# Dequantising the FFN weights beside the retention rows, and a layer norm on ScalarE

## The chip, the cores and the metric

One core of a Trainium2 chip runs the whole kernel. The metric is the device time of one execution in microseconds (us). TensorE (PE in the profile) multiplies matrices; its weight loads have a line of their own (PEld). VectorE (DVE), ScalarE (ACT) and GpSimd (POOL) do elementwise work; SyncE (SP) issues all DMAs. The engines run their own instruction streams in order and meet at semaphores.

## The reference

Eight batch rows of 512 tokens, 512 wide, in float32. Per row: a multi-scale retention with 8 heads, x + out product and layer norm; a cross attention on 64 context tokens, sum and layer norm; an FFN with 2048 hidden channels, sum and layer norm. The FFN weights come as 4-bit numbers with a scale for each block of 64 inputs and a LoRA of rank 16:

```python
def dequant4bit(q, scale):
    return (q.astype(jnp.float32) - 7.5) * jnp.repeat(scale, BLOCK, axis=1)
w = dequant4bit(q, scale) + lora          # for w_up and for w_down
# retention of a row
q, k = _xpos_rotary(q, k, s)
scores = einsum(q, k) * decay ; ret = einsum(scores, v)
ret = group_norm(ret) ; y = mish(x @ wg.T) * ret @ wo.T
```

## The kernel before, in words

Each operand of a large product is split into a hi and a lo part (F32R), and `split3` (lines 388 and 1024) makes a product of three matmuls: hi*hi, lo*hi, hi*lo.

Phase one, `retention_phase` (from line 252), is software-pipelined over rows. Each engine runs `part(b, ret, proj, more)`: part(-1) only projects row 0; part(b) for b = 0 to 6 does the retention of row b and the projections of row b+1; part(7) only the retention of row 7. Within a part, TensorE runs four head pairs (scores, `project_qk`, `head_stats`, `retention`), then a list of items in a fixed order, `then_order` (lines 48 to 60): G0 to G3 (gate projection, `project_gate`), V0 to V3 (`project_v`), ST3 (statistics of the last pair), T0 to T7 (transposes of q and k); then the out product in four chunks, `project_out`, with `chunk_state` between them, and the scores of the next row's first pair. G, V and ST items share two PSUM banks, `pas`, in turn by their place in `pass_order` (lines 43 to 46): `pass_bank` (line 430) waits until ScalarE has read the item two before (semaphore `pas_read`). VectorE turns the gate's tanh into mish in `finish_gate` (line 757), a reciprocal and a product; row statistics, `layer_norm` (line 795) and the normalisation stand at the end of a part on VectorE, the power -0.5 on POOL.

The weights are dequantised by class `Prep` (lines 159 to 248) in 16 pieces of 128x512 for up and 16 for down. A piece is a LoRA matmul into PSUM (`products`), q times scale (line 232) and the LoRA sum (line 236) on VectorE, a hi copy on ScalarE (line 241) and a lo part on POOL (line 247); SP loads q and two scale rows per piece (lines 188 and 190). The 16 up pieces stand in part(7) of phase one, which has no projections. They are written over the retention weights, in `w1_h` and `w1_l`. The 16 down pieces stand in the first part of phase two, beside the cross attention of the first FFN row.

Phase two, `ffn_rows` (line 910), runs the FFN of row b beside the cross attention of row b+1; its first part has only a cross attention. The host rotates the batch so that the row whose retention came last is the first of phase two, and stays in `x_tok`. The others pass through DRAM (`x1s`).

Of the kernel before, what the change touches and what calls it, by code (L numbers as in the profile page):

```python
# [37 lines left out]
R = 16  # L38
# [4 lines left out]
PASS_PROJ = [("G", p) for p in range(NP)] + [("V", c) for c in range(NC)]  # L43
# [4 lines left out]
THEN_BOTH = [("G", 0), ("V", 0), ("ST", 3), ("T", 0), ("T", 1), ("G", 1), ("T", 2), ("V", 1), ("T", 3), ("G", 2),  # L48
             ("T", 4), ("V", 2), ("T", 5), ("G", 3), ("T", 6), ("V", 3), ("T", 7)]
THEN_PROJ = [("G", 3), ("V", 0), ("T", 0), ("T", 1), ("V", 1), ("T", 2), ("T", 3), ("V", 2), ("T", 4), ("T", 5),  # L50
             ("V", 3), ("T", 6), ("T", 7)]
# [42 lines left out]

def stacked(a, rows, total):
# [27 lines left out]
def decoder_kernel(nc, xT, x, ctxT, ctx_in, mask, wqkT, wvgT, woT, gnw, gnb, qup, sup, bup, aup, bupl,  # L123
                   qdn, sdn, bdn, adn, bdnl, tab, consts, out, x1s):


    with nc.sbuf_tensor("w1_h", [P, NK, FF], F32R) as w1_h, nc.sbuf_tensor("w1_l", [P, NK, FF], F32R) as w1_l, \
            nc.sbuf_tensor("x_tok", [P, NC, D], F32) as x_tok:
        retention_phase(nc, w1_h, w1_l, x_tok, xT, x, wqkT, wvgT, woT, gnw, gnb, tab, consts, x1s, qup, sup, aup,
                        bupl)  # L130
        ffn_rows(nc, w1_h, w1_l, x_tok, ctxT, ctx_in, mask, bup, qdn, sdn, bdn, adn, bdnl, consts, x1s, out)
# [9 lines left out]
PIECES_BEFORE_PAIR, PIECES_AT_PAIR, PIECES_AT_NORM, PIECES_AT_OUT = [0, 2, 2, 2], [2, 1, 1, 1], 2, [1, 1, 1, 0]  # L141

PIECES_BESIDE = {7: 3, 8: 3, 9: 1, 10: 1, 11: 1, 12: 1, 13: 2}
PIECES_AHEAD = 4
# [3 lines left out]
def up_piece(n, qup, sup, w_h, w_l):  # L148

    k, f = divmod(n, FF // 512)  # L150
    cols = slice(f * 512, (f + 1) * 512)
    return qup[k * P:(k + 1) * P, cols], sup[2 * k:2 * k + 2, cols], f * 512, k * P, w_h[:, k, cols], w_l[:, k, cols]


def down_piece(t, qdn, sdn, w_h, w_l):
    return qdn[t * P:(t + 1) * P, :], sdn[2 * t:2 * t + 2, :], 0, t * P, w_h[:, t, :], w_l[:, t, :]


class Prep:


    def __init__(self, nc, sem, name, pieces, q, s, w, raw, st, lora, source, piece):
        self.nc, self.pieces, self.q, self.s, self.w, self.raw, self.st = nc, pieces, q, s, w, raw, st
        self.lora, self.source, self.piece = lora, source, piece
        self.small_in, self.q_in = sem(f"{name}_small_in"), [sem(f"{name}_q_in{i}") for i in range(len(q))]
        (self.st_hi, self.st_lo, self.lora_done, self.deq_done, self.w_done, self.hi_done, self.lo_done) = (
            sem(f"{name}_{x}") for x in ("st_hi", "st_lo", "lora_done", "deq_done", "w_done", "hi_done", "lo_done"))
        self.at = {x: 0 for x in ("load", "pe", "dve", "act", "pool")}

    def next(self, who, count):  # L170

        first = self.at[who]
        self.at[who] += count
        assert self.at[who] <= self.pieces
        return range(first, first + count)

    def load_small(self, eng):
        for dst, src in zip(self.raw, self.source):
            rows, cols = src.shape
            eng.dma_start(dst[0:rows, 0:cols], src).then_inc(self.small_in, 16)  # L180

    def load(self, eng, count):
        slots = len(self.q)
        for n in self.next("load", count):
            if n >= slots:
                eng.wait_ge(self.deq_done, n - slots + 1)
            q, scales = self.piece(n)[0:2]
            eng.dma_start(self.q[n % slots], q).then_inc(self.q_in[n % slots], 16)
            for i in range(P // QB):
                eng.dma_start(self.s[n % slots][i * QB:(i + 1) * QB, :],  # L190
                              scales[i:i + 1, :].to_broadcast([QB, 512])).then_inc(self.q_in[n % slots], 16)

    def split_small(self, act):

        act.wait_ge(self.small_in, 32)
        for dst, src, of in zip(self.st, self.raw, self.source):
            rows, cols = of.shape
            self.nc.scalar.activation(dst[0:rows, 0:cols], src[0:rows, 0:cols], ACT.Copy).then_inc(self.st_hi, 1)

    def split_small_lo(self, pool):  # L200

        for n, at in enumerate((L_AT[2], L_AT[1])):
            pool.wait_ge(self.st_hi, n + 1)
            part = (slice(at, at + R), slice(0, self.source[n].shape[1]))
            self.nc.gpsimd.tensor_tensor(self.st[n][part], self.raw[n][part], self.st[n][part].bitcast(F32),
                                         ALU.subtract).then_inc(self.st_lo, 1)
            pool.wait_ge(self.st_lo, n + 1)

    def products(self, pe, count):
        for n in self.next("pe", count):  # L210
            if n == 0:
                pe.wait_ge(self.st_hi, 2)
                pe.wait_ge(self.st_lo, 2)
            banks = len(self.lora)
            if n >= banks:
                pe.wait_ge(self.w_done, n - banks + 1)
            _, _, cols, a, _, _ = self.piece(n)
            b_st, a_st = self.st
            self.nc.tensor.matmul(self.lora[n % banks], a_st[0:LK, a:a + P], b_st[0:LK, cols:cols + 512],
                                  start=True, stop=True).then_inc(self.lora_done, 1)  # L220

    def dequantise(self, dve, count):
        for n in self.next("dve", count):
            slots, banks = len(self.q), len(self.lora)
            if n == 0:
                dve.wait_ge(self.st_hi, 2)
                dve.wait_ge(self.st_lo, 2)
            w = self.w[n % len(self.w)]
            dve.wait_ge(self.q_in[n % slots], 16 * 3 * (n // slots + 1))
            if n >= len(self.w):  # L230
                dve.wait_ge(self.lo_done, n - len(self.w) + 1)
            self.nc.vector.scalar_tensor_tensor(w, self.q[n % slots], -7.5, self.s[n % slots],  # L232
                                                ALU.add, ALU.mult).then_inc(self.deq_done, 1)
            dve.wait_ge(self.deq_done, n + 1)
            dve.wait_ge(self.lora_done, n + 1)
            self.nc.vector.tensor_tensor(w, w, self.lora[n % banks], ALU.add).then_inc(self.w_done, 1)

    def hi_parts(self, act, count):
        for n in self.next("act", count):
            act.wait_ge(self.w_done, n + 1)  # L240
            self.nc.scalar.activation(self.piece(n)[4], self.w[n % len(self.w)], ACT.Copy).then_inc(self.hi_done, 1)

    def lo_parts(self, pool, count):
        for n in self.next("pool", count):
            pool.wait_ge(self.hi_done, n + 1)
            hi, lo = self.piece(n)[4:6]
            self.nc.gpsimd.tensor_tensor(lo, self.w[n % len(self.w)], hi.bitcast(F32),
                                         ALU.subtract).then_inc(self.lo_done, 1)
# [3 lines left out]
def retention_phase(nc, w1_h, w1_l, x_tok, xT, x, wqkT, wvgT, woT, gnw, gnb, tab, consts, x1s, qup, sup, aup,  # L252
                    bupl):
    with ExitStack() as stack:
# [6 lines left out]
        def sem(name):  # L261
# [16 lines left out]
        a_raw, a_st = sb("a_raw", [LK, D]), sb("a_st", [LK, D], F32R)  # L278
# [11 lines left out]
        ln_mv, ln_ve, ln_rs = sb("ln_mv", [P, NC, 2]), sb("ln_ve", [P, NC]), sb("ln_rs", [P, NC])  # L290

# [24 lines left out]
        act_link, dve_link, pool_link = sem("act_link"), sem("dve_link"), sem("pool_link")  # L316


        raw = qk_tok[:, :, :, :, :].rearrange("p c a h d -> p (c a h d)")
# [67 lines left out]
        def _(pe):  # L387
# [155 lines left out]
            def part(b, ret, proj, more):  # L543
# [36 lines left out]
                for c in range(NC):  # L580
                    if ret:
                        project_out(b, c)
# [846 lines left out]
```

## Time and profile before

| | us |
|---|---|
| median of 3 runs (lowest to highest) | 1488.75 (1488.38 to 1489.47) |
| profiled execution | 1487.14 |
| its span, first to last instruction | 1485.4 |
| TensorE busy | 1424.7 (96%) |
| VectorE busy | 823.4 (55%) |
| ScalarE busy | 395.5 (27%) |
| POOL busy | 232.3 (16%) |

The mean granted TensorE clock is 0.968 of full speed. A busy share is an average over stages with different limits. Matmuls are pipelined, so that a row's duration is longer than the distance to the next start. A row of the timeline gives the start, the duration, the engine, the line, the operation and the tiles (out<-in); behind it, in brackets, the idle time before it and what ended that.

### The profile page before, as it was taken

Reading aid. Unit: us, or ns where it says so; the run is one execution under the profiler, and the core shown is the slowest. Engines: PE = TensorE matmul, PEld = TensorE weight load, DVE = VectorE, ACT = ScalarE, POOL = GpSimd, SP = SyncE. Lnnn points to the kernel's source line nnn. Section 1 sums busy time; section 2 is a strip of 40 time slices with the busy share of each in tenths; the row PEclk is TensorE's granted clock in tenths of the full one; section 3 lists DMA queues with packets and bytes.
Section 4 is the critical chain, followed back from the end, with each engine's and each line's share of the span. In section 5 each row is a group of like instructions: output and inputs, shape, how many; then the busy total and the mean of one; then the engine's idle time right before and its main releaser. Section 6 shows DMA issues by size and latency. Waiting matters only on the chain.

```text
span 1485.4 us, 19707 instructions
## 1 busy us (share of the span) xinstructions
PE 1424.7 (96%) x7360; PEld 1169.3 (79%) x7360; DVE 823.4 (55%) x1512; ACT 395.5 (27%) x676; POOL 232.3 (16%) x199
## 2 busy tenths in 40 slices
PE   8999999999999998665999999999999999999998
PEld 6788888888888887453888888888888888888886
DVE  5787878787878787959225234243252342432513
ACT  4322223232323232213222222222222222222221
POOL 3120202020202022336102001001020010010200
PEclk9999999999999999665999999999999999999999
DMA  6000101010111113646001002002010020020000
GB/s 240 29 1 32 54 31 53 31 53 35 50 32 53 36 44 91 180 113 180 29 1 40 28 0 67 0 0 67 0 39 28 0 67 0 0 67 0 28 1 29
DMA packets 40637, 67.95 MB, mean 46 GB/s; under 512 B 9184, under 2 KB 9312, under 8 KB 40448
## 3 DMA queue, kind: packets, MB, share of 16 engines
q1 hardware_dynamic: 40608, 67.56, 14.4%
q8 instruction: 18, 0.29, 0.1%
q14 instruction: 11, 0.09, 0.0%
HBM read 51.82 MB, written 15.73 MB: 45 GB/s over the span
## 4 chain that ended last, share of the span: by engine, by line
PE 53%; DVE 2%; issue 1%; DMA 0%; SPq 0%; ACT 0%; POOL 0%; POOLq 0%; DVEq 0%
PE pup L1025 8%; PE pup L1026 8%; PE pup L1027 8%; PE pdn L1025 8%; PE pdn L1027 8%; PE pdn L1026 8%; PE pxa L1046 2%; PE pxa L1076 1%; PE pxa L1038 1%; DVE w_new L232 1%; PE pxa L1066 0%; PE pxa L1067 0%; DMA mask_s<-in_mask 0%; DVE x_tok L1299 0%; PE pxa L1054 0%
## 5 line engine op out<-in xcount | busy, mean ns | idle before, releaser
L1214 DVE TENSOR_TENSOR hid_l<-hid,hid_h 128x512 fp32r<-128x512 f32 x128 | 94.9, 742 | 446.7 <-ACT hid_h L1174 446.5
L1173 ACT ACTIVATE hid<-pup,bup_s 128x512 f32<-128x512 f32 x128 | 88.1, 688 | 523.8 <-PE pup L1027 523.8
L1025 PE MATMUL pdn<-wd_h,hid_h 128*128 128x512 f32 x512 | 206.2, 403 | 0.0
L1025 PE MATMUL pup<-x_h,w_h 128*128 128x512 f32 x512 | 202.7, 396 | 0.0
L1026 PE MATMUL pup<-x_h,w_l 128*128 128x512 f32 x512 | 202.4, 395 | 0.0
L1026 PE MATMUL pdn<-wd_h,hid_l 128*128 128x512 f32 x512 | 202.3, 395 | 0.0
L1027 PE MATMUL pdn<-wd_l,hid_h 128*128 128x512 f32 x512 | 202.2, 395 | 0.0
L1027 PE MATMUL pup<-x_l,w_h 128*128 128x512 f32 x512 | 202.0, 395 | 0.0
L761 DVE RECIPROCAL sc_T<-sc_T 128x512 f32<-128x512 f32 x32 | 107.1, 3347 | 16.1 <-ACT sc_T L648 16.1
L1025 PEld LDWEIGHTS pup<-x_h,w_h 128*128 128x128 f32 x512 | 96.6, 189 | 22.7
L1027 PEld LDWEIGHTS pdn<-wd_l,hid_h 128*128 128x128 f32 x512 | 96.0, 187 | 23.3
L1027 PEld LDWEIGHTS pup<-x_l,w_h 128*128 128x128 f32 x512 | 96.5, 188 | 22.6
L1026 PEld LDWEIGHTS pup<-x_h,w_l 128*128 128x128 f32 x512 | 96.6, 189 | 22.1
L1025 PEld LDWEIGHTS pdn<-wd_h,hid_h 128*128 128x128 f32 x512 | 96.2, 188 | 21.5 <-DVE hid_l L1214 0.4
L1026 PEld LDWEIGHTS pdn<-wd_h,hid_l 128*128 128x128 f32 x512 | 96.2, 188 | 20.8
L389 PE MATMUL acc<-w_h,x_h 128*128 128x512 f32 x224 | 90.6, 404 | 1.2 <-DVE state L775 1.2
L390 PE MATMUL acc<-w_h,x_l 128*128 128x512 f32 x224 | 87.8, 392 | 0.0
L391 PE MATMUL acc<-w_l,x_h 128*128 128x512 f32 x224 | 87.3, 390 | 0.0
L1174 ACT ACTIVATE hid_h<-pup,bup_s 128x512 fp32r<-128x512 f32 x128 | 87.1, 681 | 0.0
L1370 POOL TENSOR_TENSOR ln_rs<-ln_ve,half 128x4 f32<-128x4 f32 x8 | 8.5, 1062 | 469.9 <-DVE ln_ve L1295 469.9
L617 ACT ACTIVATE hm<-pas 128x2 f32<-128x2 f32 x32 | 5.4, 170 | 228.7 <-PE pas L525 228.7
L878 POOL TENSOR_TENSOR rot_a<-rot_a,rot_b 128x512 f32<-128x512 f32 x32 | 41.1, 1285 | 97.6 <-DVE qk_tok L725 97.6
(197 smaller groups left out, 2500.2 us busy)
## 6 DMA issues: line engine op xcount, KB each, us to landing
x_tok<-in_x SPq DMA_DIRECT2D x8, 1024.0 KB, 5.3
out<-z_out SPq DMA_DIRECT2D x30, 256.0 KB, 2.1
x_raw<-in_xT SPq DMA_DIRECT2D x7, 1024.0 KB, 7.0
x_scratch<-x_tok SPq DMA_DIRECT2D x7, 1024.0 KB, 4.4
x_tok<-x_scratch SPq DMA_DIRECT2D x7, 1024.0 KB, 5.5
x_raw<-in_qup SPq DMA_DIRECT2D x16, 256.0 KB, 4.8
qk_tok<-in_sup SPq DMA_DIRECT2D x32, 128.0 KB, 5.1
x2b<-in_qdn SPq DMA_DIRECT2D x16, 256.0 KB, 4.0
```

The lines of the kernel that those rows point to most:

```text
L389: nc.tensor.matmul(dst, lh, rh, start=first, stop=False)
L390: nc.tensor.matmul(dst, ll, rh, start=False, stop=False)
L391: return nc.tensor.matmul(dst, lh, rl, start=False, stop=last)
L761: link(nc.vector.reciprocal(tmp, tmp))
L878: nc.gpsimd.tensor_tensor(rot_a[:, :, :, :], rot_a[:, :, :, :], rot_b[:, :, :, :], ALU.add).then_inc(pool_link, 1)
L1025: nc.tensor.matmul(dst, lh, rh, start=first, stop=False)
L1026: nc.tensor.matmul(dst, ll, rh, start=False, stop=False)
L1027: return nc.tensor.matmul(dst, lh, rl, start=False, stop=last)
L1046: last = nc.tensor.matmul(pxa[0][:, c * M:(c + 1) * M], x1_T[:, k, c * P:(c + 1) * P], ctx_T[:, k, :], start=(k == 0), stop=(k == NK - 1))
L1173: nc.scalar.activation(hid[:, f % 2, :], pup[f % 2][:, :], ACT.Relu, bias=bup_s[:, f:f + 1])
L1174: nc.scalar.activation(hid_h[:, f % NHID, :], pup[f % 2][:, :], ACT.Relu, bias=bup_s[:, f:f + 1]).then_inc(hid_done, 1)
L1214: return nc.vector.tensor_tensor(dst, a, hi.bitcast(F32), ALU.subtract)
```

## The change

The dequantisation moves out of part(7) and out of phase two into the parts -1 to 6 of phase one, in four turns per part, 32 in all: class `Stock` takes the place of `Prep`. Turn i of part b makes piece n = 4(b+1) + i. Its LoRA product L(i) becomes an item of the TensorE list in a `pas` bank; VectorE scales after a gate is finished; POOL adds the LoRA sum and makes the lo part; ScalarE copies the product out of PSUM, splits the next LoRA operand and makes the hi part. Hi and lo are stored in a DRAM scratch, `wsc`. All retention weights stay in place until part(7); then the up weights are loaded into `w1_h` and `w1_l`, and phase two loads the down weights at its start. There are four slots for scales and products (`pc_w`), one for q, for the raw LoRA operand, for its split and for the hi and lo parts. The normalisation of phase one's layer norm moves from VectorE to ScalarE as scale and bias, for which POOL makes one more small product; on SP the store of a row and the next load of `x_tok` move into the following part.

```diff
-PASS_BOTH = [("ST", 0), ("ST", 1), ("ST", 2), ("G", 0), ("V", 0), ("ST", 3), ("G", 1), ("V", 1), ("G", 2), ("V", 2),
-             ("G", 3), ("V", 3)]
+PASS_PROJ = [("G", 0), ("G", 1), ("G", 2), ("G", 3), ("V", 0), ("L", 0), ("V", 1), ("L", 1), ("V", 2), ("L", 2),
+             ("V", 3), ("L", 3)]
+PASS_BOTH = [("ST", 0), ("ST", 1), ("ST", 2), ("G", 0), ("V", 0), ("ST", 3), ("G", 1), ("V", 1), ("L", 0), ("G", 2),
+             ("V", 2), ("L", 1), ("G", 3), ("V", 3), ("L", 2), ("L", 3)]
+THEN_BOTH = [("G", 0), ("V", 0), ("ST", 3), ("T", 0), ("T", 1), ("G", 1), ("T", 2), ("V", 1), ("L", 0), ("T", 3),
+             ("G", 2), ("T", 4), ("V", 2), ("L", 1), ("T", 5), ("G", 3), ("T", 6), ("V", 3), ("L", 2), ("T", 7)]
+THEN_PROJ = [("G", 3), ("V", 0), ("L", 0), ("T", 0), ("T", 1), ("V", 1), ("L", 1), ("T", 2), ("T", 3), ("V", 2),
+             ("L", 2), ("T", 4), ("T", 5), ("V", 3), ("L", 3), ("T", 6), ("T", 7)]
...
+class Stock:
+    def load_q(self, sp, n):
+        wait(sp, self.scaled, n)
+        sp.dma_start(self.q[:, :], self.qs[n]).then_inc(self.q_in, 16)
+    def load_s(self, sp, n, slot):
+        wait(sp, self.lo_done, n - 3)
+        for r in range(P // QB):
+            sp.dma_start(self.w[r * QB:(r + 1) * QB, slot, :],
+                         self.ss[n, r:r + 1, :].to_broadcast([QB, 512])).then_inc(self.s_in[slot], 16)
+    def load_lora(self, sp, n):
+        wait(sp, self.st_lo, 2 * n)
+        sp.dma_start(self.l_raw[:, :], self.ls[n]).then_inc(self.l_in, 16)
+    def store(self, sp, n):
+        sp.wait_ge(self.lo_done, n + 1)
+        sp.dma_start(self.wsc[n].rearrange("a p c -> p a c"), self.hl[:, :, :].bitcast(F32)).then_inc(self.stored, 16)
+    def split_lora(self, act, n):
+        act.wait_ge(self.l_in, 16 * (n + 1))
+        self.nc.scalar.activation(self.l_st[:, :], self.l_raw[:, :], ACT.Copy).then_inc(self.st_hi, 1)
+    def split_lora_lo(self, pool, n):
+        pool.wait_ge(self.st_hi, n + 1)
+        for half, (at, cols) in enumerate(((L_AT[1], slice(0, P)), (L_AT[2], slice(P, P + 512)))):
+            rows = slice(at, at + R)
+            self.nc.gpsimd.tensor_tensor(self.l_st[rows, cols], self.l_raw[rows, cols],
+                                         self.l_st[rows, cols].bitcast(F32), ALU.subtract).then_inc(self.st_lo, 1)
+            pool.wait_ge(self.st_lo, 2 * n + half + 1)
+    def product(self, pe, n, bank):
+        pe.wait_ge(self.st_lo, 2 * (n + 1))
+        self.nc.tensor.matmul(bank[:, :], self.l_st[:, 0:P], self.l_st[:, P:P + 512],
+                              start=True, stop=True).then_inc(self.l_done, 1)
+    def read_product(self, act, n, bank, pas_read):
+        act.wait_ge(self.l_done, n + 1)
+        wait(act, self.summed, n)
+        self.nc.scalar.activation(self.l_sum[:, :], bank[:, :], ACT.Copy).then_inc(pas_read, 1)
+    def scale(self, dve, b, i):
+        n = self.at(b, i)
+        dve.wait_ge(self.q_in, 16 * (n + 1))
+        dve.wait_ge(self.s_in[i], 16 * 2 * (b + 2))
+        self.nc.vector.scalar_tensor_tensor(self.w[:, i, :], self.q[:, :], -7.5, self.w[:, i, :],
+                                            ALU.add, ALU.mult).then_inc(self.scaled, 1)
+    def add(self, pool, n, slot, pas_read, read):
+        pool.wait_ge(self.scaled, n + 1)
+        pool.wait_ge(pas_read, read)
+        w = self.w[:, slot, :]
+        self.nc.gpsimd.tensor_tensor(w, w, self.l_sum[:, :], ALU.add).then_inc(self.summed, 1)
+    def hi(self, act, n, slot):
+        act.wait_ge(self.summed, n + 1)
+        wait(act, self.stored, 16 * n)
+        self.nc.scalar.activation(self.hl[:, 0, :], self.w[:, slot, :], ACT.Copy).then_inc(self.hi_done, 1)
+    def lo(self, pool, n, slot):
+        pool.wait_ge(self.hi_done, n + 1)
+        self.nc.gpsimd.tensor_tensor(self.hl[:, 1, :], self.w[:, slot, :], self.hl[:, 0, :].bitcast(F32),
+                                     ALU.subtract).then_inc(self.lo_done, 1)
...
@@ SP, part(b, ret, proj, more)
+                def turn(i):
+                    n = stock.at(b, i)
+                    left = (NP if more else 0) + NP - 1 - i
+                    if left >= 1:
+                        stock.load_q(sp, n + 1)
+                    if left >= 3:
+                        stock.load_s(sp, n + 3, (i + 3) % NP)
+                    if not (first and i == 0):
+                        stock.store(sp, n - 1)
+                    if left >= 2:
+                        stock.load_lora(sp, n + 2)
...
+                if proj:
+                    for i in range(NP):
+                        turn(i)
+                else:
+                    sp.wait_ge(g_done, NP * B)
+                    sp.wait_ge(v_done, NC * B)
+                    sp.wait_ge(stock.stored, 16 * 2 * NF)
+                    for k in range(NK):
+                        for a, w in enumerate((w1_h, w1_l)):
+                            sp.dma_start(w[:, k, :].rearrange("p (f c) -> p f c", f=4).bitcast(F32),
+                                         wsc[4 * k:4 * k + 4, a].rearrange("f p c -> p f c")).then_inc(up_in, 16)
@@ PE
                     if ret:
                         project_out(b, c)
+                        if proj and c == 2:
+                            stage("L", 3)
@@ ACT
+                def turn(i, bank):
+                    n = stock.at(b, i)
+                    stock.read_product(act, n, bank, pas_read)
+                    if more or i < NP - 1:
+                        stock.split_lora(act, n + 1)
+                    if not (first and i == 0):
+                        stock.hi(act, n - 1, (i - 1) % NP)
...
+                if not proj:
+                    stock.hi(act, 2 * NF - 1, NP - 1)
...
+                if ret:
+                    if proj:
+                        stage("L", 3)
+                    act.wait_ge(lnrs_done, b + 1)
+                    for c in range(NC):
+                        last = nc.scalar.activation(x_tok[:, c, :], x_tok[:, c, :], ACT.Identity, bias=ln_nb[:, c:c + 1],
+                                                    scale=ln_rs[:, c:c + 1])
+                    last.then_inc(x1_done, 1)
@@ DVE
                     for p in range(1 if ret else 0, NP):
                         finish_gate(b + 1, p, link)
+                        stock.scale(dve, b, p - 1 if ret else p)
...
                 if ret:
                     layer_norm(b, link)
+                    if proj:
+                        stock.scale(dve, b, NP - 1)
@@ POOL
+                def turn(i):
+                    n = stock.at(b, i)
+                    if not (first and i == 0):
+                        stock.lo(pool, n - 1, (i - 1) % NP)
+                        pool.wait_ge(stock.lo_done, n)
+                    else:
+                        pool.wait_ge(rot_done, NC)
+                    if more or i < NP - 1:
+                        stock.split_lora_lo(pool, n + 1)
+                    stock.add(pool, n, i, pas_read, pass_base(b) + order.index(("L", i)) + 1)
...
+                if proj:
+                    for i in range(NP - 1 if ret else NP):
+                        turn(i)
                 if ret:
                     pool.wait_ge(lnve_done, b + 1)
...
+                    nc.gpsimd.tensor_tensor(ln_nb[:, :], ln_nm[:, :], ln_rs[:, :], ALU.mult).then_inc(lnrs_done, 1)
+                    if proj:
+                        turn(NP - 1)
@@ ffn_rows, SP: first part
+                        for f in range(0, NF, 4):
+                            for a, w in enumerate((wd_h, wd_l)):
+                                sp.dma_start(w[:, f:f + 4, :].bitcast(F32),
+                                             wsc[NF + f:NF + f + 4, a].rearrange("f p c -> p f c")).then_inc(wd_in[f // 4], 16)
```

## Rows read from the trace of the kernel before

**Rows 1.** The page, busy tenths of TensorE in 40 equal slices of the span.
```profile
PE   8999999999999998665999999999999999999998
```
**Rows 2.** Windows: us, busy per engine (instructions), granted clock, DMA share, GB/s.
```profile
62.00:580.00 518.00, 517.95 (x3176) 433.01 (x3176) 409.33 (x742) 145.33 (x278) 92.76 (x92) 1.00 0.11 39
580.00:648.00 68.00, 43.12 (x225) 32.58 (x224) 58.84 (x119) 13.78 (x24) 26.20 (x22) 0.70 0.56 151
648.00:698.00 50.00, 28.85 (x91) 20.40 (x92) 36.20 (x64) 13.07 (x20) 24.79 (x15) 0.50 0.80 207
```
**Rows 3.** Timeline of VectorE in the last row's retention.
```profile
597.39 0.69 DVE L729 BATCH_NORM_STATS2 bn<-pret 128x6 f32<-128x512 f32 x1
...
608.53 0.69 DVE L729 BATCH_NORM_STATS2 bn<-pret 128x6 f32<-128x512 f32 x1
...
629.41 0.69 DVE L683 TENSOR_TENSOR y_l<-y_t,y_h 128x512 fp32r<-128x512 f32 x1
...
642.24 0.69 DVE L783 TENSOR_TENSOR x_tok<-pret,x_tok 128x512 f32<-128x512 f32 x1
```
**Rows 4.** Groups by line: busy us, mean ns of one, idle before (POOL and ScalarE).
```profile
L905 POOL TENSOR_TENSOR ln_rs<-ln_ve,half 128x4 f32<-128x4 f32 x8 | 8.1, 1016 | 225.6 <-DVE ln_ve L801 225.6
L247 POOL TENSOR_TENSOR w_l<-qk_tok,w_h 128x512 fp32r<-128x512 f32 x16 | 20.8, 1302 | 28.3 <-ACT w_h L241 28.0
L205 POOL TENSOR_TENSOR a_st<-a_raw,a_st 16x512 fp32r<-16x512 f32 x1 | 1.3, 1287 | 0.1
L198 ACT ACTIVATE a_st<-a_raw 80x512 fp32r<-80x512 f32 x1 | 0.6, 627 | 0.0
```
**Rows 5.** Timeline of TensorE: first transpose and first up product of phase two.
```profile
650.02 3.84 PE L1038 MATMUL pxa<-ident_s,x_tok 128*128 128x128 f32 x16 [7.82 <-DMA ident_s<-in_consts]
...
698.22 0.78 PE L1025 MATMUL pup<-x_h,w_h 128*128 128x512 f32 x1
```
**Rows 6.** Timeline of one row: VectorE's gate 1, T5, ScalarE's read of V2, T7.
```profile
409.85 0.69 DVE L762 SCALAR_TENSOR_TENSOR gate<-sc_T,gate 128x512 f32<-128x512 f32 x1
...
411.13 0.60 PE L469 MATMUL psc<-cst,qk_tok 128*128 128x128 f32 x4
...
411.33 0.60 ACT L634 ACTIVATE v_tok<-pas 128x512 f32<-128x512 f32 x1 [0.44 <-PE pas L391]
...
417.54 0.60 PE L469 MATMUL psc<-cst,qk_tok 128*128 128x128 f32 x4
```
**Rows 7.** Timeline of TensorE: a LoRA product and its successor at full clock.
```profile
636.10 0.40 PE L219 MATMUL acc<-x_h,a_st 80*128 80x512 f32 x1
...
636.33 0.40 PE L389 MATMUL pret<-wo_h,y_h 128*128 128x512 f32 x1
```
**Rows 8.** Timeline of SP: the issue of one piece's q and scale loads.
```profile
612.12 0.33 SPq L188 DMA_DIRECT2D x_raw<-in_qup  x1
...
612.49 1.11 SPq L190 DMA_DIRECT2D qk_tok<-in_sup  x2
```
**Rows 9.** DMA issues: KB each, median us from issue to landing.
```profile
out<-z_out SPq DMA_DIRECT2D x30, 256.0 KB, 2.1
...
x_scratch<-x_tok SPq DMA_DIRECT2D x7, 1024.0 KB, 4.4
...
bdn_s<-in_bdnl SPq DMA_DIRECT2D x1, 160.0 KB, 2.6
```
**Rows 10.** One tile's instructions on VectorE: ns min/median/max, first and last start.
```profile
L744 DVE TENSOR_TENSOR ab<-ab,hm x32: 159/1274/1289, 79.1 to 627.0; 128x1 f32<-128x1 f32 x32
```
**Rows 11.** Timeline of part(-1): first reciprocal, T4 and T5, first qk of row 1.
```profile
41.77 3.34 DVE L761 RECIPROCAL sc_T<-sc_T 128x512 f32<-128x512 f32 x1
...
51.72 1.04 PE L469 MATMUL psc<-cst,qk_tok 128*128 128x128 f32 x8
...
62.05 0.47 PE L389 MATMUL acc<-w_h,x_h 128*128 128x512 f32 x1 [1.17 <-DVE state L775]
```
**Rows 12.** Windows, columns as in rows 2: the start of the last out product.
```profile
624.00:628.00 4.00, 4.00 (x10) 3.13 (x10) 1.92 (x5) 1.25 (x3) 1.79 (x2) 0.50 0.43 135
```

More of the change, by code:

```diff
@@ L159 @@
[L159 to L248, printed above, removed]
@@ L254, in retention_phase @@
+def retention_phase(nc, w1_h, w1_l, x_tok, xT, x, wqkT, wvgT, woT, gnw, gnb, tab, consts, x1s, qs, ss, ls, wsc,
+                    up_in):
     with ExitStack() as stack:
@@ L355, in _ @@
             sp.dma_start(v_tok[:, :, :], wvg[:, :, 0:D]).then_inc(wv_in, 16)
-            def part(b, ret, proj, more):
+            for n in range(NP - 1):
+                stock.load_s(sp, n, n)
+            stock.load_lora(sp, 0)
+            stock.load_q(sp, 0)
+            stock.load_lora(sp, 1)
+            def part(b, ret, proj, more):
+                first = isinstance(b, int) and b < 0
+                def turn(i):
[9 more added lines that the diff above has]
+                        stock.load_lora(sp, n + 2)
                 if more:
@@ L376, in part @@
-                if not proj:
-                    prep.load(sp, prep.pieces - len(prep.q))
-                if ret and proj:
-                    sp.wait_ge(x1_done, b + 1)
-                    sp.dma_start(x1s[b].rearrange("(c p) n -> p c n", p=P), x_tok[:, :, :]).then_inc(x1_out, 16)
-                    sp.wait_ge(x1_out, 16 * (b + 1))
-                if proj:
-                    sp.dma_start(x_tok[:, :, :], x[b + 1].rearrange("(c p) n -> p c n", p=P)).then_inc(xtok_in, 16)
-            run(sp, part)
+                if not proj:
+                    stock.store(sp, 2 * NF - 1)
@@ L386, in _ @@
+            part(-1, False, True, True)
+            part(0, True, True, True)
+            with sp.Fori(1, B - 2) as b:
+                part(b, True, True, True)
+            part(B - 2, True, True, False)
+            part(B - 1, True, False, False)
         @block.tensor
@@ L552, in stage @@
                         head_stats(b, n, bank)
+                    elif what == "L":
+                        stock.product(pe, stock.at(b, n), bank)
                     elif what == "V":
@@ L631, in stage @@
                         read_stats(b, i, bank)
+                    elif what == "L":
+                        turn(i, bank)
                     elif what == "V":
@@ L666, in part @@
                         norm_pair(b, NP - 1)
-                if not proj:
-                    prep.hi_parts(act, PIECES_AT_NORM + sum(PIECES_AT_OUT))
                 if more:
@@ L889, in part @@
             def part(b, ret, proj, more):
+                order = pass_order(ret, proj)
+                first = isinstance(b, int) and b < 0
+                def turn(i):
[8 more added lines that the diff above has]
+                    stock.add(pool, n, i, pas_read, pass_base(b) + order.index(("L", i)) + 1)
+                if first:
+                    pool.wait_ge(first_xlo, NK)
+                    stock.split_lora_lo(pool, 0)
+                if not proj:
+                    stock.lo(pool, 2 * NF - 1, NP - 1)
                 for p in range(NP):
@@ L1142, in part @@
                         down(b, f - 1)
-                    else:
-                        prep.products(pe, PIECES_BESIDE.get(f, 0))
-                if not ffn:
-                    prep.products(pe, PIECES_AHEAD)
                 for k in range(NK):
@@ L1198, in part @@
                     beside(f)
-                    if not ffn:
-                        prep.hi_parts(act, PIECES_BESIDE.get(f, 0))
                 if xattn:
@@ L1362, in _ @@
         def _(pool):
-            prep.split_small_lo(pool)
             pool.wait_ge(init, 1)
```

195 lines of the change are left out of this document (66 added, 129 removed).

## The prediction

> **What bounds the kernel now.** I read the page's slices first: TensorE is busy nine tenths or more nearly everywhere, with one dip between the two phases [rows 1]. A table of windows sizes it. In the seven rows that hold both retention and projections (62 to 580 us) TensorE is idle for 0.05 us of 518 [rows 2]; in the FFN, from 698 us, each slice shows a nine [rows 1]. There, everything added to TensorE's queue, and every wait put in front of it, is paid in full. Between 580 and 698 us it is the other way round: TensorE works 72 of 118 us, at a granted clock of 0.70 and 0.50, and VectorE is the busy one (58.8 of 68 us, 36.2 of 50) [rows 2]. That stretch is the last row's retention (no projections beside it) and the first row's cross attention (no FFN beside it); the dequantisation of 32 weight pieces stands in both. So the question is an exchange: what leaves these 118 us, against what is put into rows that have no gap.
>
> **The change, part by part.** All sums are made against the profiled execution, 1487.1 us (span 1485.4), which is 1.6 below the median of 1488.75.
>
> *The tail, 580 to 698 us.* In the last row a pair takes from one bn_stats to the next 608.53 - 597.39 = 11.1 us [rows 3], three pieces of dequantisation on VectorE among it. Without them the pair's loop on VectorE is two masks 1.3, variance 0.4, the power on POOL and back 0.7, affine 0.5, moments 1.1 and gated 1.8: 5.8, with a wait for the retention products at half clock about 6.3. The first pair gains little, since ScalarE must first split piece 31 and POOL finish it, behind the moved norm of row 6. I get the last y_l at 611 in place of 629.41 + 0.69 = 630.1 [rows 3]: 19 saved (16 to 22). From there to the last residual at 642.24 [rows 3] were 12.1 us with four LoRA products and some half clock; 9.6 without: 2.5 saved (0 to 3). The layer norm on ScalarE costs about 1 more on this path: one more POOL instruction, between 0 and the 1.02 of the power [rows 4], and four activations for four tensor_scalars. The cross attention runs from 650.02 to 698.22 [rows 5], 48.2 us; following its own chain without the pieces (scores, softmax, four reads of 1.3 to 2, statistics, norm, transposes) I get 33.5: 14.7 saved (11 to 17). Together -35 (-41 to -27). That the reloads of 8.4 MB twice lie beside other work is taken as covered: the first set can be issued near 597 and has until the first product near 663; if the cover is gone it is rival C.
>
> *The rows, seven times.* All times in this part are those of one row, around 400 us.
> (a) Four LoRA products on TensorE. The nearest one at full clock started 0.23 before its successor (636.10 and 636.33) [rows 7]: 0.9 per row.
> (b) The two pas banks alternate. With an L between them, G2 now takes the bank of V1 and G3 that of V2, which TensorE left only a moment ago. V2's last product ends at 411.13, ScalarE reads it from 411.33 for 0.60 [rows 6]; L1 and T5 fill 0.58 of the 0.80. With the same at V1, where ScalarE comes 0.1 later, 0.6 per row (0.4 to 1.0).
> (c) L2 waits. Its operand is the LoRA piece split on ScalarE and POOL, and both are queued behind one load. The chain: VectorE ends the gate product at 409.85 + 0.69, and the scale of piece 0 stands right behind it: done at 411.15 at the earliest. SP's next DMA (q of piece 1) waits for that, then come two scale rows, the store and the LoRA load; q and scales take 0.33 + 1.11 to issue [rows 8], so the LoRA load goes out near 413.2. It is 205 KB behind about 1 MB of the same turn. Landing: 2.1 us for 256 KB, 2.6 for 160 KB, 4.4 for 1024 KB [rows 9]; I take 3.8, since the whole turn's bytes are nearer to the last: 417.0, with ends 415.8 and 418. Then, on ScalarE, split_lora (0.63 for 512 columns [rows 4], so 0.78 for 640) and the hi copy of piece 0 (512 columns, 0.63); on POOL the lo part (1.30) and two small subtractions (0.4 and 1.29) [rows 4]; with hand-overs 4.7: L2 can start at 421.7. TensorE is there when V3 ends, 417.54 [rows 6] plus what (a) and (b) added, 418.5. It waits 3.2 (2.0 to 4.2). Behind L2 in its queue stand T7 and all of the out products, so nothing hides it; ScalarE, blocked in the same turn, also delays G3's read, and with it the last reciprocal, by as much, so VectorE gives no slack back.
> Row: 0.9 + 0.6 + 3.2 = 4.7; seven rows +33 (24 to 40). L3 stands behind three out products and has some 3 us to spare. The four norm instructions that leave VectorE are worth nothing here, since TensorE is the bound where they stood, nor do they cost on ScalarE, which is idle then.
> A one-column VectorE product with both inputs in SBUF took 0.16 us at best and 1.27 in the median, when POOL's rotation ran beside it [rows 10]. The Trainium skill, SBUF — State Buffer, section Who interferes with whom, says that such an instruction and a POOL instruction that reads SBUF exclude each other, the later one blocking fully. By that, the gate product and the scale would wait until POOL's split of piece 1 ends, some 0.5 us later per row, and the sum would be 3.5 higher; by the unblocked rows it is as above.
>
> *The first part, once.* VectorE's first reciprocal starts at 41.77 [rows 11]; with a scale behind each gate the first scale ends at 46.4, its LoRA load goes out at 47.9, lands near 51, and 4.7 later L2 may start, 55.7. TensorE is there at 51.72 + 0.23 [rows 11]: 3.7 lost. L3 needs a load that can go only after that split: near 63.7, TensorE is there at 59.8. T6's and T7's reads and the next x_h stand behind a third such load on ScalarE, the state sums alternate with x_lo on VectorE, and the product that stood at 62.05 [rows 11] comes near 72.5. With a little half clock +11 (6 to 14).
>
> *Costed at nothing:* loads of scales three pieces ahead, stores, and x_tok's moved load (due at the residual, 60 us later). If SP's order held them up, the first to notice would be the residual.
>
> Sum: 1487.1 + 33 + 11 - 35 = 1496.1; on the median's side 1497.7.
>
> **The rivals.**
> *A, the loads land as when alone* (the other side). If the turn's LoRA load lands in 2.1 [rows 9], L2 waits 1.5, a row costs 3.0, seven 21; each wait of the first part is 1.7 shorter, 8. Then 21 + 8 - 35 = -6: 1482.7. It decides at a landing of about 2.7 us, where cost equals gain. For it: ident-sized and 256 KB transfers do land in 2.1. Against: q, scales and store of the same turn are issued within 2 us ahead of it.
> *B, the clock falls at L2.* After a stretch of short waits TensorE ran from 624 to 628 us at a granted clock of 0.50, 10 products in 4 us, one per 0.40 in place of 0.23 [rows 12]. If each wait at L2 did that, the out products would lose some 1.7 per row: +12, 1509.7. Against: the rows before L2 are dense. The Trainium skill, TensorE: Matmul & The Clock Gate, section HAM oscillation, says that idle gaps between bursts let the next burst start at the lower clock; by that rule B holds, and 1509.7 is the sum.
> *C, the reload takes the place of the dequantisation*, so that the change doesn't do what it says. At 4.4 us per MB [rows 9] the first 8.4 MB end 35 us after 597, at 632, and the identity and context loads queue behind them, 5 us late or, with the stores ahead, 9: 1507. Against: 1024 KB loads queued together in a row need not each pay their full landing.
>
> **How the numbers follow.** Forecast 0.48, A 0.24, B 0.20, C 0.08. The forecast's own ends are 1477.7 (24 + 6 - 41) and 1515.7 (40 + 14 - 27), each needing all three terms at one end. The range 1479 to 1518 leaves out B's upper half and the lowest part of A. Faster by over 0.2% (3 us, about what a measurement of this kernel can tell from no change) needs most of A or the forecast's low tail: 0.23. Within it: the rest of A and the forecast's lower middle, 0.12. Slower: 0.65.
>
> **What would show it.** Right: TensorE idle before L2 for some 3 us in every row, released by POOL's l_st subtraction; ScalarE waiting for the LoRA DMA in turns 1 and 2; a row period longer by 4.7 us; the first row's qk near 72; the stretch from the last row's retention to the first up product near 83 us. Wrong: no gap at L2 (the load lands early, A), granted clock under 1 in the rows (B), TensorE released by ident or up_in (C), or the tail keeping more than 91 us.

## The result, and the profile after

The changed kernel takes 1527.64 us (median of 4, 1525.01 to 1527.85) against 1489.11 (1488.38 to 1490.05) of the kernel before, measured beside it: a ratio of 1.0254, 95% interval 1.0237 to 1.0272. The profiled execution took 1527.85 with a span of 1526.1, 40.7 us above the span before. The forecast was 1497.7 with a range to 1518.

The page of the kernel after, TensorE's busy tenths and granted clock in 40 slices:

```profile
PE   8689989989998989866799999999999999999998
PEclk9999999999999999986799999999999999999999
```

In place of one dip between two dense phases [rows 1] there are eights all through phase one. Four rows of TensorE's timeline cut the span: row 1's first qk product, the last row's first scores, the first transpose and the first up product of phase two. Of the kernel after:

```profile
81.53 0.77 PE L405 MATMUL acc<-w_h,x_h 128*128 128x512 f32 x1 [3.05 <-DVE state L802]
...
654.88 1.16 PE L512 MATMUL psc<-q_T,k_T 64*128 64x128 f32 x16
...
705.23 3.84 PE L1068 MATMUL pxa<-ident_s,x_tok 128*128 128x128 f32 x16 [9.13 <-DMA ident_s<-in_consts]
...
737.49 0.78 PE L1055 MATMUL pup<-x_h,w_h 128*128 128x512 f32 x1
```

The second of them in the timeline of the kernel before (the others are in [rows 11] and [rows 5]):

```profile
580.02 1.16 PE L496 MATMUL psc<-q_T,k_T 64*128 64x128 f32 x16
```

| stretch | before | after | change | forecast |
|---|---|---|---|---|
| first part, to row 1's first qk product | 62.05 | 81.53 | +19.5 | +11 |
| seven rows, to the last row's first scores | 517.97 | 573.35 | +55.4 | +33 |
| tail, to the first up product | 118.2 | 82.6 | -35.6 | -35 |
| FFN, to the end | 787.2 | 788.6 | +1.4 | 0 |

The tail is as forecast; the rows and the first part cost 31 us more than that. Windows of the kernel after over the seven rows, the last row's retention and the first cross attention (columns as in [rows 2]):

```profile
82.00:655.00 573.00, 544.16 (x3206) 448.75 (x3206) 419.74 (x752) 207.90 (x383) 208.78 (x204) 0.97 0.29 93
655.00:697.00 42.00, 29.05 (x208) 23.37 (x208) 27.64 (x74) 7.25 (x13) 7.56 (x9) 0.84 0.71 260
697.00:737.00 40.00, 19.23 (x74) 15.35 (x75) 17.56 (x45) 5.98 (x9) 2.23 (x3) 0.54 0.75 255
```

TensorE is idle for 29 of 573 us in the rows, where it was idle for 0.05, and the mean granted clock there is 0.97 in place of 1.00. The chain that ends at L2, in one row of the kernel after (all engines; start, duration; in brackets the idle before and what ended it):

```profile
377.84 1.82 POOL L209 TENSOR_TENSOR pc_l_st<-pc_l_raw,pc_l_st 16x128 fp32r<-16x128 f32 x2
...
379.01 1.21 DVE L789 SCALAR_TENSOR_TENSOR gate<-sc_T,gate 128x512 f32<-128x512 f32 x1
...
380.14 0.68 DVE L227 SCALAR_TENSOR_TENSOR pc_w<-pc_q,pc_w 128x512 f32<-128x512 int32 x1
...
380.98 0.34 SPq L184 DMA_DIRECT2D pc_q<-in_qs  x1
...
383.62 0.34 SPq L194 DMA_DIRECT2D pc_l_raw<-in_ls  x1
...
387.19 0.74 ACT L202 ACTIVATE pc_l_st<-pc_l_raw 80x640 fp32r<-80x640 f32 x1 [4.17 <-DMA pc_l_raw<-in_ls]
...
388.52 1.26 POOL L243 TENSOR_TENSOR pc_hl<-pc_w,pc_hl 128x512 fp32r<-128x512 f32 x1 [6.20 <-ACT pc_hl L239]
...
388.83 0.58 ACT L657 ACTIVATE sc_T<-pas 128x512 f32<-128x512 f32 x1
...
389.86 1.78 POOL L209 TENSOR_TENSOR pc_l_st<-pc_l_raw,pc_l_st 16x128 fp32r<-16x128 f32 x2
```

TensorE's timeline in the same row, L2 and two products behind it:

```profile
391.70 0.50 PE L215 MATMUL pas<-pc_l_st 80*128 80x512 f32 x1 [3.75 <-POOL pc_l_st L209]
...
393.61 0.63 PE L406 MATMUL pret<-wo_h,y_l 128*128 128x512 f32 x1
394.04 0.63 PE L407 MATMUL pret<-wo_l,y_h 128*128 128x512 f32 x1
```

The scale of piece 0 ends at 380.82; q goes right behind it and the LoRA load 2.8 us later; ScalarE stands for 4.17 us until it lands; L2 starts 10.9 us after the scale (forecast 10.6). The products behind L2 follow each other at 0.43 us in place of 0.23. Windows of the same row show why:

```profile
385.00:388.00 3.00, 2.95 (x14) 2.11 (x12) 0.41 (x1) 0.81 (x2) 0.00 (x0) 1.00 0.78 243
388.00:391.70 3.70, 0.00 (x0) 0.00 (x0) 0.60 (x1) 3.67 (x8) 2.97 (x3) 1.00 0.09 16
391.70:394.00 2.30, 2.30 (x10) 1.94 (x11) 2.30 (x1) 0.94 (x2) 1.28 (x1) 0.81 0.95 301
394.00:397.00 3.00, 3.00 (x10) 2.38 (x9) 1.75 (x3) 1.41 (x3) 0.08 (x1) 0.57 0.32 88
397.00:404.00 7.00, 7.00 (x40) 6.06 (x40) 5.67 (x10) 2.41 (x5) 4.78 (x4) 1.00 0.56 177
```

Behind the idle 3.7 us the granted clock is at its lower level (1.2 of 2.4 GHz) for most of 3 us. Laid beside a row of before, product by product, this row falls behind by 0.25 at L0, 0.36 at G2, 0.25 at L1, 0.27 at G3, 4.24 at L2 (3.75 of it idle), 1.57 over the nine products behind it and 0.25 at L3: 7.19.

### The profile page after: what moved, and what is told of

Same layout as the page of the kernel before. It is cut to its first block, busy times and chain, and to the rows that moved or that the text cites. A ratio compares the mean times of both kernels' runs of the same rounds, so it can differ in the third digit from the quotient of the medians.

```text
span 1526.1 us, 20410 instructions
## 1 busy us (share of the span) xinstructions
PE 1434.5 (94%) x7360; PEld 1175.8 (77%) x7360; DVE 785.2 (51%) x1456; ACT 450.0 (29%) x768; POOL 319.6 (21%) x299
## 4 chain that ended last, share of the span: by engine, by line
PE 52%; DVE 1%; issue 0%; POOL 0%; DMA 0%; ACT 0%; POOLq 0%; SPq 0%; DVEq 0%
PE pup L1055 8%; PE pup L1056 8%; PE pup L1057 8%; PE pdn L1055 8%; PE pdn L1057 8%; PE pdn L1056 8%; PE pxa L1076 2%; PE pxa L1106 1%; PE pxa L1068 1%; PE pxa L1096 1%; PE pxa L1097 1%; PE pxa L1084 0%; DVE bn6b L1306 0%; DVE bn6b L1268 0%; DVE x_tok L1316 0%
## 5 line engine op out<-in xcount | busy, mean ns | idle before, releaser
L243 POOL TENSOR_TENSOR pc_hl<-pc_w,pc_hl 128x512 fp32r<-128x512 f32 x32 | 41.0, 1282 | 141.3 <-ACT pc_hl L239 141.3
L209 POOL TENSOR_TENSOR pc_l_st<-pc_l_raw,pc_l_st 16x128 fp32r<-16x128 f32 x64 | 58.3, 911 | 17.7 <-ACT pc_l_st L202 12.3
```

The source lines that it names most:

```text
L209: self.nc.gpsimd.tensor_tensor(self.l_st[rows, cols], self.l_raw[rows, cols], self.l_st[rows, cols].bitcast(F32), ALU.subtract).then_inc(s ...
L243: self.nc.gpsimd.tensor_tensor(self.hl[:, 1, :], self.w[:, slot, :], self.hl[:, 0, :].bitcast(F32), ALU.subtract).then_inc(self.lo_done, 1)
```

## The experiments

**e1_sp_order**: the LoRA load no longer behind the q load.

```diff
-                    if left >= 1:
-                        stock.load_q(sp, n + 1)
                     if left >= 3:
                         stock.load_s(sp, n + 3, (i + 3) % NP)
...
                     if left >= 2:
                         stock.load_lora(sp, n + 2)
+                    if left >= 1:
+                        stock.load_q(sp, n + 1)
```

> The changed kernel with one edit: in SP's turn the scale loads, the store and the LoRA load stand ahead of the q load. Theory: L2 waits because its LoRA load stands in SP's queue behind the q load, which waits for the scale of piece 0 (done 380.8 in one row); freed of that it can go near 380.0 in place of 383.6, lands near 383.6, and L2 can start near 388.1, when TensorE arrives at 387.95. So the 3.75 us of idle before L2 fall to under 0.6 in each row, the half clock behind it (1.57 us) goes too, a row is 81.4 - 5.2 = 76.2 us; the first part gains 4 to 8. 1527.6 - 42 = 1485 (1478 to 1492). Rival: the load is late because of the bytes of its turn, so that it lands no earlier when issued earlier: row 81, time 1520 or more.

Measured 1488.87 us, ratio to before 0.9999 (0.9989 to 1.0008): 38.8 us back from one load moved. The same place in a row, rows of all engines:

```profile
360.91 0.34 SPq L194 DMA_DIRECT2D pc_l_raw<-in_ls  x1
361.01 0.68 DVE L227 SCALAR_TENSOR_TENSOR pc_w<-pc_q,pc_w 128x512 f32<-128x512 int32 x1
...
365.15 0.74 ACT L202 ACTIVATE pc_l_st<-pc_l_raw 80x640 fp32r<-80x640 f32 x1 [1.26 <-DMA pc_l_raw<-in_ls]
...
369.71 0.50 PE L215 MATMUL pas<-pc_l_st 80*128 80x512 f32 x1 [0.84 <-POOL pc_l_st L209]
```

The load now goes ahead of the scale's end, 3.6 us earlier, and L2 waits 0.5 to 1.2 in place of 3.5 to 5.0; a row takes 76.9 (76.2 expected) and the first part 78.1, a gain of 3.4 where 4 to 8 were expected. The wait at L2 was the queue's order, not the bytes: the load that now goes earlier takes no less time to land, 4.4 us in the median against 3.6 in the changed kernel.

**e2_fill** and **e9_fill_ahead**: is it the idle time that lowers the clock? 16 products that nobody reads, between V3 and L2: in e2_fill behind the wait for L2's bank, in e9_fill_ahead ahead of it.

```diff
+if what == "L" and n == 2 and ret:     # e9: here; e2: below the next line
+    pe.wait_ge(y_done, NP * b + NP - 1)
+    for j in range(16):
+        nc.tensor.matmul(pret[0][:, :], x_h[:, 0, 0:P], wqk_h[:, 0, 0:D], start=True, stop=True)
 bank = pass_bank(b, ret, proj, (what, n))
```

> The changed kernel with 16 products of 512 columns more in each row, that nobody reads, on TensorE between V3 and L2 (3.65 us at full clock): the wait at L2 is filled, not removed. Theory: it is TensorE's idle time that lowers the granted clock behind L2, so the out products run at full clock and a row is 1.57 us shorter although more is computed: 1527.6 - 11 = 1516.6 (1514 to 1519). Rival: the clock falls for another reason there (the DMA bytes of the turn, the LoRA product itself): the granted clock behind L2 stays near 0.57 and the time at 1527 (1525 to 1530).

Measured 1524.22, ratio 1.0232 (1.0215 to 1.0249). Windows of e2_fill, the fill and what follows L2:

```profile
389.40:393.00 3.60, 3.60 (x16) 2.99 (x17) 2.50 (x1) 2.02 (x4) 2.90 (x3) 1.00 0.53 182
393.00:396.00 3.00, 3.00 (x17) 2.47 (x16) 2.15 (x3) 1.61 (x3) 0.00 (x0) 1.00 0.34 112
```

The fill in TensorE's timeline of e2_fill:

```profile
389.34 3.93 PE L573 MATMUL pret<-w_h,x_h 128*128 128x512 f32 x16 [2.07 <-ACT gate L663]
```

The clock stays at 1.00 behind L2, and from L2 to L3 a row takes 10.70 us in place of 12.40. Yet 3.4 us came back and not 11, and none of it in the rows: a row takes 81.8, where most took some 81.5 (in the traces the difference lies in the first part, 79.34 in place of 81.53, whose code is the same). The fill began only after 2.07 us of waiting for ScalarE's read of G3, since ScalarE stood at the LoRA load, and L2 now starts 66.0 us behind its row's first qk product in place of 63.9. So L2 had two late things, its operand and its bank, from one cause.

> e2_fill with the 16 unread products ahead of the wait for L2's bank instead of behind it. In e2_fill that wait (for ScalarE's read of G3, 2.1 us, since ScalarE stood at the LoRA load) came first and the 3.65 us of products after it, so L2 started 1.3 us later than without them, and what the clock gave back (granted 1.00 in place of 0.57 behind L2) was mostly eaten. Theory: with the products in the wait itself L2 starts as in the changed kernel and the out products run at full clock: a row 81.4 - 1.6 = 79.9, time 1527.6 - 11 = 1516.6 (1513 to 1520). Rival: the full clock behind L2 is worth less than its 1.6 us, because something else then holds the out products (y_done, the residual's reads): 1524, as e2_fill.

Measured 1512.58, ratio 1.0158 (1.0141 to 1.0175), 15 us below the changed kernel with 112 products more in it, and just below the range expected; a row takes 79.9. TensorE's timeline in e9_fill_ahead:

```profile
382.00 3.79 PE L569 MATMUL pret<-w_h,x_h 128*128 128x512 f32 x16
386.06 0.51 PE L215 MATMUL pas<-pc_l_st 80*128 80x512 f32 x1 [0.27 <-POOL pc_l_st L209]
```

The window behind L2 in e9_fill_ahead:

```profile
387.60:391.00 3.40, 3.40 (x21) 2.95 (x20) 3.36 (x5) 1.60 (x3) 0.00 (x0) 1.00 0.43 140
```

L2 starts where it did in the changed kernel (64.06 us behind the row's first qk product, 63.89 there), but from L2 to L3 each of the seven rows takes 10.8 us, where the changed kernel took 12.4 in five, 13.23 in the fifth and 12.70 in the seventh. So in these rows the half clock is the idle time's doing. It is worth 1.6 us in most rows and 12.4 in all.

**e8_l2_late**: L2 behind the first out product, the load left where it was.

```diff
-             ("G", 2), ("T", 4), ("V", 2), ("L", 1), ("T", 5), ("G", 3), ("T", 6), ("V", 3), ("L", 2), ("T", 7)]
+             ("G", 2), ("T", 4), ("V", 2), ("L", 1), ("T", 5), ("G", 3), ("T", 6), ("V", 3), ("T", 7)]
...
-                        if proj and c == 2:
-                            stage("L", 3)
+                        if proj and c % 2 == 0:
+                            stage("L", 2 + c // 2)
...
                     if proj:
+                        stage("L", 2)
                         stage("L", 3)
```

> The changed kernel with one edit: L2 stands behind the first out product instead of behind V3; its LoRA load stays where it was in SP's queue. Theory: L2's operand is ready at 391.7 in the row looked at, TensorE would now arrive at 392.5, so L2 doesn't wait; T7 then is the next to wait, 1.0 us, because ScalarE reads T5 only after its wait for the LoRA load (388.9 against TensorE's arrival at 387.95). Row 81.4 - 2.75 - 1.57 = 77.1, seven rows -30: 1497 (1492 to 1503). Rival: the wait follows L2 or goes to L3: 1515 or more.

Measured 1499.41, ratio 1.0072 (1.0055 to 1.0089). TensorE's timeline in one row of e8_l2_late:

```profile
376.18 0.66 PE L485 MATMUL psc<-cst,qk_tok 128*128 128x128 f32 x4 [1.13 <-ACT k_T L639]
...
387.63 0.50 PE L215 MATMUL pas<-pc_l_st 80*128 80x512 f32 x1 [0.51 <-POOL pc_l_st L209]
```

The second of these rows is L3. T7 waits 1.13 for ScalarE and L3 0.51; L2 no longer waits, and a row takes 77.8 to 79.0 behind a first one of 80.07 (77.1 expected). What stands late on ScalarE is the second wait in line, as expected.

**e3_ln_dve**: the normalisation back on VectorE.

```diff
 # VectorE, end of layer_norm
+dve.wait_ge(lnrs_done, b + 1)
+for c in range(NC):
+    last = nc.vector.tensor_scalar(x_tok[:, c, :], x_tok[:, c, :], ln_mv[:, c, 0:1],
+                                   ln_rs[:, c:c + 1], ALU.subtract, ALU.mult)
 # ScalarE: its four activations go; POOL: ln_nb goes
```

> The changed kernel with the normalisation of phase one's layer norm back on VectorE, as before the change (four tensor_scalars, no ln_nb on POOL). Theory: worth nothing in the rows, where TensorE is the bound, and about 1 us in the last row: 1527.6 (1525 to 1530), the stretch from the last row's retention to phase two's first transpose shorter by 0 to 1.5. Rival: on VectorE it delays the scale of the fourth turn and with it the next row's first masks: 1532 or more.

Measured 1544.36, ratio 1.0372 (1.0354 to 1.0389): 16.7 us worse than the changed kernel; rows two to six take 84.2 to 85.9. The rival's price held, though its place is the next row's rotation, not its masks. VectorE's and POOL's timeline at a row's end in e3_ln_dve:

```profile
422.29 1.30 POOL L243 TENSOR_TENSOR pc_hl<-pc_w,pc_hl 128x512 fp32r<-128x512 f32 x1
422.36 3.98 DVE L826 TENSOR_SCALAR x_tok<-x_tok,ln_mv,ln_rs 128x512 f32<-128x512 f32 x4 [1.15 <-POOL ln_rs L939]
423.74 1.86 POOL L209 TENSOR_TENSOR pc_l_st<-pc_l_raw,pc_l_st 16x128 fp32r<-16x128 f32 x2 [0.16 <-POOL pc_hl L243]
426.26 0.68 DVE L227 SCALAR_TENSOR_TENSOR pc_w<-pc_q,pc_w 128x512 f32<-128x512 int32 x1
426.87 0.68 DVE L743 TENSOR_TENSOR rot_a<-acc,tab_s 128x512 f32<-128x512 f32 x1
```

TensorE's timeline behind it, the second qk chunk of the next row:

```profile
428.86 0.66 PE L405 MATMUL acc<-w_h,x_h 128*128 128x512 f32 x1 [1.85 <-DVE qk_tok L747]
```

The same four tensor_scalars in the kernel before:

```profile
362.51 1.92 DVE L804 TENSOR_SCALAR x_tok<-x_tok,ln_mv,ln_rs 128x512 f32<-128x512 f32 x4 [1.13 <-POOL ln_rs L905]
```

They take 3.98 beside POOL's turn, 1.92 without it; with the scale behind them VectorE starts the next row's rotation 2.6 us later behind its last ln_ve than before (5.82 against 3.22), and the second qk chunk waits 1.85 and, in five of six rows, runs at half clock after.

**e6_before_ln_act**: the kernel before with the normalisation on ScalarE and nothing else of the change.

> The kernel before with one part of the change: the normalisation of phase one's layer norm on ScalarE, with POOL's small product. Theory: worth nothing without the dequantisation turns: TensorE is busy through the rows of before, so VectorE's 3.7 us there are slack; the last row up to 1 us longer: 1489.5 (1488 to 1491). Rival: VectorE's start of the next row is on the path there too, as e3_ln_dve showed with the turns: 1480 or less.

Measured 1490.19, ratio 1.0010 (1.0001 to 1.0020); a row takes 74.15 as before. Without turns that move is worth nothing; with them it is what keeps VectorE on time (e3_ln_dve).

**e4_late_loads**: the first scale and q loads after the v weights.

```diff
+stock.load_lora(sp, 0)
+sp.wait_ge(wv_in, 16)
 for n in range(NP - 1):
     stock.load_s(sp, n, n)
-stock.load_lora(sp, 0)
 stock.load_q(sp, 0)
```

> The changed kernel with its first six scale rows and the first q load issued only when the v weights have landed. Theory: in the first part VectorE's first rotation starts at 29.4 in place of 26.1 because these loads share the DMA engines with the v weights (15.2 us from issue to landing); without them the first transpose is back at 44.4 in place of 47.6: first part 3 us shorter, 1524.5 (1523 to 1526). Rival: the first transposes are late because POOL's split of the LoRA operand stands ahead of its rotation: no change, 1527.6.

Measured 1524.57, ratio 1.0232 (1.0213 to 1.0251), 3.1 us below the changed kernel, though the two intervals overlap. The first transpose in TensorE's timeline of the kernel after:

```profile
47.59 1.25 PE L485 MATMUL psc<-cst,qk_tok 128*128 128x128 f32 x8 [2.08 <-POOL qk_tok L901]
```

The same in e4_late_loads:

```profile
45.02 1.09 PE L486 MATMUL psc<-cst,qk_tok 128*128 128x128 f32 x8 [0.63 <-POOL qk_tok L902]
```

The v weights land 12.6 us after issue in place of 15.2 (12.1 in the kernel before). POOL's split still stands ahead of its rotation here, so the rival does not hold. The size is less sure: in the four other runs with the first part of the changed kernel (e2_fill, e3_ln_dve, e8_l2_late, e9_fill_ahead) this row stands at 45.61 to 47.35 and row 1's first qk product at 79.10 to 81.10, against 47.59 and 81.53 in the changed kernel itself.

**e5_banks**: e1_sp_order without the bank waits and with L2 later.

```diff
+                    if what == "L":
...
+                        stock.product(pe, m, pret[0] if n < 2 else pas[n - 2])
+                        return
...
-                        if proj and c == 2:
-                            stage("L", 3)
+                        if proj and c % 2 == 0:
+                            stage("L", 2 + c // 2)
```

> e1_sp_order, and TensorE's LoRA products of turns 0 and 1 go to the pret bank that is free then, those of turns 2 and 3 to the two pas banks after V3, that of turn 2 behind the first out product. Theory: in e1_sp_order a row is 76.9 us, 2.75 above the 74.15 of before; of that G2 and G3 wait 0.63 for a bank that holds V1 and V2, L2 waits 0.8 to 1.2, and 1.05 are the four products. The first two go: row 75.3, 1488.9 - 11 = 1478 (1474 to 1481). Rival: ScalarE's later turns then hold up x_h or the norm, and another wait of the same size takes their place: 1485 or more.

Measured 1481.41, ratio 0.9952 (0.9936 to 0.9969): 7.5 us below e1_sp_order where 11 were expected, between the forecast's range and the rival's. A row takes 76.1 in place of 75.3; in three of the seven the third out product waits 0.2 to 0.4 for the residual's read; what the rest is stays open.

**e7_first**: e5_banks, and the first part in another order.

```diff
-             ("L", 2), ("T", 4), ("T", 5), ("V", 3), ("L", 3), ("T", 6), ("T", 7)]
+             ("T", 4), ("T", 5), ("V", 3), ("T", 6), ("T", 7)]
...
+                if not ret:
+                    stage("L", 2)
                 for c in range(NC):
...
                 if proj:
                     scores(b + 1, 0)
+                if not ret:
+                    stage("L", 3)
```

> e5_banks, and in the first part: the first scale and q loads wait for the v weights as in e4_late_loads; L2 behind all transposes and L3 behind the first scores, x_h ahead of both on ScalarE; the fourth scale behind the state sums on VectorE; q loads ahead in turns 1 to 3. Theory: the first part's cost (row 1's first qk product at 62.05 before, 81.5 after, 78.1 in e1_sp_order) is waits at L2 and L3 (2.7 and 4.5 us there), 3 us of the v weights' landing and ScalarE's reads queued behind a LoRA load; without them the first qk product stands near 67 to 69: 10 us below e5_banks, 1468 (1463 to 1473). Rival: the first part is bound by VectorE (gates, scales, state sums), so that the product stays past 74: 1473 or more.

Measured 1470.15 (1467.21 to 1472.81), ratio 0.9883 (0.9867 to 0.9900): faster than both kernels. Row 1's first qk product stands at 68.0, and TensorE is nearly dense again in the window of the seven rows:

```profile
68.00:598.50 530.50, 528.48 (x3205) 438.91 (x3204) 421.18 (x752) 209.68 (x386) 213.68 (x209) 1.00 0.32 103
```

## Why the prediction was wrong

**Right: the tail.** -35 forecast, -35.6 measured, and by its parts: the last y_l 32.0 us after the row's first scores (31 forecast), the stretch to phase two's first transpose 50.35 in place of 70.0 (19.65 saved; forecast 19 + 2.5 - 1), the cross attention 32.3 (forecast 33.5). Rival C did not happen: eight reload DMAs of 1 MB landed 14 to 15 us after issue, and the wait for the identity was 9.13 us against 7.82 [rows 5], 1.3 more where C had up to 9.

**Right: the landing.** The LoRA load landed 3.6 us after issue in the median of 32 (3.8 forecast), so rival A, with 2.1, did not happen either.

**Right: the mechanism at L2**, shown by e1_sp_order and e8_l2_late: the load behind q behind the scale, ScalarE and POOL behind the load. Term (c) was 3.2 and measured 4.0 in the mean of seven rows (3.5 to 5.0), inside its ends but for the worst row. Terms (a) 0.9 and (b) 0.6 measured 1.2 and 0.6. Half a microsecond of (c) is the gate product ahead of the scale, in every row: 1.2 us beside POOL's split, 0.69 alone [rows 6]. The forecast put the unblocked value into its sum. The Trainium skill, SBUF — State Buffer, section Who interferes with whom, says that a VectorE instruction with two SBUF inputs and a POOL instruction that reads SBUF exclude each other; the 1.21 us of that row agree with it.

**Wrong: the clock behind L2 at nothing.** The sum for a row ended with the wait (4.7), and rival B, the half clock, had 0.20, because "the rows before L2 are dense". They are, and the clock fell all the same in each of the seven rows: 12.4 us in all where B had 12, shown by e9_fill_ahead. The dense stretch ahead did not keep the clock up through the 3.5 to 5.0 us of idle that followed. So B's condition and price came true, and its total, 1509.7, still missed by 18, for the other terms below. The Trainium skill, TensorE: Matmul & The Clock Gate, section HAM oscillation, which says that gaps between bursts let the next one start at the lower clock, agrees with the row shown above (0.57).

**Wrong in size: the first part**, +11 against +19.5, outside its 6 to 14. Its waits at L2 (3.7 forecast, 3.52 measured) and L3 (about 4, 4.57) were right. The product forecast near 72.5 came 9.0 later: 3.2 ahead of the first transpose (47.59 in place of 44.41; 45.02 in e4_late_loads, where the loads of scales and q no longer share the DMA engines with the v weights), 2.2 from there to L3, with products at half clock behind the first transpose, and 3.6 behind L3, where ScalarE's late k_T (2.35 idle) and the state sums (3.05 idle) follow each other. The step that failed is "a little half clock", and that first loads were costed at nothing. e7_first takes 13.5 of the 19.5 away, by the order of loads and items, with e1's and e5's edits in it; some 2 us of the 19.5 change from one execution to the next (e4_late_loads).

**Also missed**: the first of the seven rows starts at half clock, is 2.0 us behind the others ahead of L2's wait and takes 83.15 us. In the fifth (82.38) the clock stays low longer behind L2, the seventh (82.9) has the longest wait, and the other four take 81.4 to 81.7. The FFN starts at a granted clock of 0.50 for 3 us and 0.68 for 2, where before it was 0.58 for 2.

**Costed at nothing, and wrong as a reason: the layer norm.** That the move itself brings nothing is shown by e6_before_ln_act. But the forecast called VectorE's normalisation slack in the changed kernel as well; e3_ln_dve prices it at 16.7 us there.

By terms, the span grew by 40.7 where the sum had 9: of these 31.7, 12.4 are the clock behind L2, 8.5 the first part, 5.6 L2's wait (28.0 against 7 x 3.2), 2.6 the terms (a) and (b) by the one row laid out above, 2.0 the start of the first row and 1.4 the FFN, less 0.6 in the tail. That is 31.9, so nothing of size is left over.

## What to carry to other kernels

Order a DMA queue by when each transfer's own wait is over: one load that waits for a late event holds up all that stand behind it, and here moving one load gave 38.8 us. Where TensorE is the bound, price a wait ahead of it as the idle time plus a half clock that may follow (here 3.75 and 1.6 us in a row), and look for a second thing (here a bank) that the same cause makes late. An edit that is worth nothing alone can be what another edit of the same change lives on, so cost it with the other in place.

## What the runs showed of the hardware that was not expected

How long TensorE idled does not by itself tell whether the clock falls. Two waits at L2 in the changed kernel, in the first part and in the first of the seven rows, are equally long; behind the first the granted clock stays at 1.00, behind the second it is 0.57:

```profile
60.41 0.47 PE L215 MATMUL pas<-pc_l_st 80*128 80x512 f32 x1 [3.52 <-POOL pc_l_st L209]
...
147.20 0.67 PE L215 MATMUL pas<-pc_l_st 80*128 80x512 f32 x1 [3.50 <-POOL pc_l_st L209]
```

```profile
60.41:64.41 4.00, 4.00 (x21) 3.18 (x21) 3.97 (x3) 0.60 (x1) 1.54 (x1) 1.00 0.78 256
147.20:151.20 4.00, 4.00 (x13) 3.27 (x14) 3.97 (x3) 1.41 (x3) 1.27 (x1) 0.57 0.65 221
```

It also stayed at 1.00 behind the 1.70 to 2.29 us ahead of the fill in all seven rows of e2_fill, and behind T7's waits of up to 2.13 us in e8_l2_late. Behind the 1.85 us in e3_ln_dve it fell in five of six rows, here in one of them:

```profile
427.00:429.00 2.00, 0.15 (x3) 0.14 (x2) 2.00 (x5) 0.00 (x0) 1.39 (x2) 1.00 0.43 94
429.00:433.00 4.00, 4.00 (x11) 3.15 (x12) 2.29 (x6) 0.00 (x0) 2.21 (x2) 0.57 0.85 271
```

What tells these apart was not tried. Four VectorE tensor_scalars took twice as long beside POOL's turn as without (3.98 and 1.92 us); that POOL is the cause is read from the traces, as no run differs in POOL's turn alone.
